# Vector pairs behind scalar pairs on VectorE, and refills in two groups, in the first edge stage of a graph network

## The diff under test

VectorE's four vector pairs become the first four of the twelve, and it makes them in one run right behind its scalar pairs instead of between the rounds; its ring has six buffers in place of four. The order of the twelve tiles (component `i`, half `k` of `x_v`, half `m` of `a_v`) is now `VQ`. The refills of `x_v` and `a_v` wait for the pairs that read that half instead of for all pairs, and count on two semaphores: `vector_spread` (`x_v` half 0, `a_v` 0 to 2) and `rest_spread` (`x_v` half 1, `a_v` 3). In the second edge stage two load semaphores become one.

```diff
-    SS, VV = "PPPPDDDDDDDDDDDD", "PDPPDPPDPPDP"
+    SS, VV = "PPPPDDDDDDDDDDDD", "DDDDPPPPPPPP"
...
-    NB = {"D": 4, "P": 4}
+    NB = {"D": 6, "P": 4}
+    VQ = [(i, k, m) for m in range(2) for k in range(2) for i in range(3)]
...
+        def last_of(e, wanted):
+
+            own = [v for v, x in zip(VQ, VV) if x == e]
+            return NS[e] + max([n + 1 for n, v in enumerate(own) if wanted(v)], default=0)
...
+                def pairs_made(c, wanted):
+
+                    wait_for(sp, made_d, (c - 1) * len(OF["D"]) + last_of("D", wanted), MOST)
+                    waits_alone(sp, T)
+                    wait_for(sp, made_p, (c - 1) * len(OF["P"]) + last_of("P", wanted), MOST)
+                    waits_alone(sp, T)
+
                 def spread_x_v(c, b, k):
 
-                    if k == 0:
-                        wait_for(sp, made_d, c * len(OF["D"]), MOST)
-                        waits_alone(sp, T)
-                        wait_for(sp, made_p, c * len(OF["P"]), MOST)
-                        waits_alone(sp, T)
+                    pairs_made(c, lambda v: v[1] == k)
                     wait_for(sp, y_used, 16 * (c - 1) + 8 * k + 8, MOST)
...
                 def spread_a_v(c, b, j):
 
+                    if j % 2 == 0:
+                        pairs_made(c, lambda v: v[2] == j // 2)
                     wait_for(sp, y_used, 16 * (c - 1) + 4 * j + 4, MOST)
...
                     if c:
+                        spread_a_v(*c, 3)
                         spread_x_v(*c, 1)
-                        spread_a_v(*c, 3)
                         clear(*c)
...
                         store_a_v(*n)
+                        spread_a_v(*n, 0)
+                        spread_a_v(*n, 1)
                         spread_x_v(*n, 0)
-                        for j in range(3):
-                            spread_a_v(*n, j)
+                        spread_a_v(*n, 2)
...
                 def pairs_vector(c, b, q):
-                    if OF["D"][NS["D"]] == len(SS) + q:
-                        dve.wait_ge(vector_spread, 288 * (c + 1))
+                    if q == 0:
+                        dve.wait_ge(vector_spread, 192 * (c + 1))
+                    if VQ[q][1] == 1 and VQ[q - 1][1] == 0:
+                        dve.wait_ge(rest_spread, 96 * (c + 1))
                     out = duo_buffer(dve, c, len(SS) + q)
...
                             if SS[q] == "D":
                                 pairs_scalar(*c, q)
+                        for q in range(len(VV)):
+                            if VV[q] == "D":
+                                pairs_vector(*c, q)
                     if n:
                         scale(*n)
                     for a in range(8):
-                        for q in VV_AT.get(a, ()):
-                            if c and VV[q] == "D":
-                                pairs_vector(*c, q)
```

More of the change, by code:

```diff
@@ L639, in stage_edges0 @@
          p2_made, msg_made, made_d, made_p, duo_summed, y_made, y_used, y_summed, u_copied, r_copied, same_made, added,
-         zeroed, agg_cleared, stored, scalar_spread, vector_spread) = (
+         zeroed, agg_cleared, stored, scalar_spread, vector_spread, rest_spread) = (
             sem("e0_" + n) for n in (
@@ L644, in stage_edges0 @@
                 "u_copied", "r_copied", "same_made", "added", "zeroed", "agg_cleared", "stored",
-                "scalar_spread", "vector_spread"))
+                "scalar_spread", "vector_spread", "rest_spread"))
         made = {"D": made_d, "P": made_p}
+        def last_of(e, wanted):
+            own = [v for v, x in zip(VQ, VV) if x == e]
+            return NS[e] + max([n + 1 for n, v in enumerate(own) if wanted(v)], default=0)
         def pipeline(eng, step):
@@ L708, in store_x @@
                     waits_alone(sp, T)
-                    wait_for(sp, vector_spread, 288 * (c - 1), MOST)
+                    wait_for(sp, vector_spread, 192 * (c - 1), MOST)
+                    waits_alone(sp, T)
+                    wait_for(sp, rest_spread, 96 * (c - 1), MOST)
                     waits_alone(sp, T)
@@ L739, in store_a_v @@
                     sp.dma_start(DR["a_v"][b], aT_v[:, :]).then_inc(stored, 16)
-                def spread_x_v(c, b, k):
-                    if k == 0:
-                        wait_for(sp, made_d, c * len(OF["D"]), MOST)
-                        waits_alone(sp, T)
-                        wait_for(sp, made_p, c * len(OF["P"]), MOST)
-                        waits_alone(sp, T)
+                def pairs_made(c, wanted):
+                    wait_for(sp, made_d, (c - 1) * len(OF["D"]) + last_of("D", wanted), MOST)
+                    waits_alone(sp, T)
+                    wait_for(sp, made_p, (c - 1) * len(OF["P"]) + last_of("P", wanted), MOST)
+                    waits_alone(sp, T)
+                def spread_x_v(c, b, k):
+                    pairs_made(c, lambda v: v[1] == k)
                     wait_for(sp, y_used, 16 * (c - 1) + 8 * k + 8, MOST)
@@ L751, in spread_x_v @@
                         at = 32 * i + 16 * k
-                        sp.dma_start(x_v[:, i, k, :], bcast(DR["x_v"][b, at:at + 16, :], 1, 8)).then_inc(vector_spread, 16)
+                        sp.dma_start(x_v[:, i, k, :], bcast(DR["x_v"][b, at:at + 16, :], 1, 8)).then_inc(
+                            rest_spread if k else vector_spread, 16)
                 def spread_a_v(c, b, j):
+                    if j % 2 == 0:
+                        pairs_made(c, lambda v: v[2] == j // 2)
                     wait_for(sp, y_used, 16 * (c - 1) + 4 * j + 4, MOST)
@@ L762, in spread_a_v @@
                         at = 32 * i + 8 * j
-                        sp.dma_start(a_v[:, i, j, :], bcast(DR["a_v"][b, at:at + 8, :], 0, 16)).then_inc(vector_spread, 16)
+                        sp.dma_start(a_v[:, i, j, :], bcast(DR["a_v"][b, at:at + 8, :], 0, 16)).then_inc(
+                            rest_spread if j == 3 else vector_spread, 16)
                 def step(o, c, n, n2):
@@ L768, in step @@
                     if c:
+                        spread_a_v(*c, 3)
                         spread_x_v(*c, 1)
-                        spread_a_v(*c, 3)
                         clear(*c)
-                    if c:
                         rows_of(*c)
@@ L814, in pairs_vector @@
                     if OF["P"][NS["P"]] == len(SS) + q:
-                        pool.wait_ge(vector_spread, 288 * (c + 1))
+                        pool.wait_ge(vector_spread, 192 * (c + 1))
+                        pool.wait_ge(rest_spread, 96 * (c + 1))
                     out = duo_buffer(pool, c, len(SS) + q)
-                    i, k, m = q // 4, q % 4 // 2, q % 2
+                    i, k, m = VQ[q]
                     nc.gpsimd.tensor_tensor(out[:, :, :], bcast(x_v[:, i, k, :], 1, 2), a_v[:, i, 2 * m:2 * m + 2, :],
@@ L1014, in sum_duo @@
                     else:
-                        v = q - len(SS)
-                        first = 32 + 4 * (v % 4 // 2) + 2 * (v % 2)
+                        _, k, m = VQ[q - len(SS)]
+                        first = 32 + 4 * k + 2 * m
                     for n in range(2):
@@ L1192, in stage_edges1 @@
         put = [sb(f"e1_put{b}", [P, TPG], I32) for b in range(GB)]
-        es_loaded = [sem(f"e1_es_loaded{b}") for b in range(GB)]
-        rows_loaded = [sem(f"e1_rows_loaded{b}") for b in range(GB)]
+        loaded = [sem(f"e1_loaded{b}") for b in range(GB)]
         gathered = [sem(f"e1_gathered{b}") for b in range(GB)]
@@ L1220, in load @@
                     sp.dma_start(es[b][:, :, :].rearrange("p t c -> p (t c)"),
-                                 es_v[:, bass.ds(g * (TPG * 64), TPG * 64)]).then_inc(es_loaded[b], 16)
+                                 es_v[:, bass.ds(g * (TPG * 64), TPG * 64)]).then_inc(loaded[b], 16)
                     sp.dma_start(rows[b][:, :, :].rearrange("p t q -> p (t q)"),
-                                 W["dst_rows"][bass.ds(g * (TPG * P), TPG * P)].partition_broadcast(NP)).then_inc(rows_loaded[b], 16)
+                                 W["dst_rows"][bass.ds(g * (TPG * P), TPG * P)].partition_broadcast(NP)).then_inc(loaded[b], 16)
                 in_turns(sp, NGR, GB, (load, 5, NGR))
@@ L1296, in compare @@
                     g = GB * turn + b
-                    dve.wait_ge(rows_loaded[b], 16 * (turn + 1))
+                    dve.wait_ge(loaded[b], 32 * (turn + 1))
                     if reused(turn):
@@ L1448, in turn_es @@
                     g = GB * turn + b
-                    pe.wait_ge(es_loaded[b], 16 * (turn + 1))
+                    pe.wait_ge(loaded[b], 32 * (turn + 1))
                     wait_for(pe, sums_copied, g - 3, NGR)
```

## The computation

```python
u0 = jnp.einsum('nu,nv,uvw->nw', xs, a0, Wu_ss) * INV64 + jnp.einsum('nui,nvi,uvw->nw', xv, a1, Wu_vv) * (INV_SQRT3 * INV32)
u1 = jnp.einsum('nu,nvi,uvw->nwi', xs, a1, Wu_sv) * INV_SQRT2048 + jnp.einsum('nui,nv,uvw->nwi', xv, a0, Wu_vs) * INV_SQRT2048
```

## Where the time went without the edit

| What | Value |
|---|---|
| Time, median of 3 | 5268.82 us (5267.54 to 5274.75) |
| Profiled execution: time / span | 5327.4 us / 5325.6 us |
| Busy in the span: TensorE / VectorE / GpSimd | 86% / 77% / 69% |
| 1600 to 2600 us, inside the stage: TensorE / VectorE / GpSimd busy | 927.14 / 889.50 / 765.05 us |
| same stretch: granted TensorE clock, DMA share, GB/s | 0.98, 0.71, 173 |
| VectorE, one tile of scalar pairs (line 874), whole span | mean 1216 ns |
| GpSimd, one tile of vector pairs (line 818), whole span | mean 3063 ns |
| VectorE, one `weigh` (line 909), whole span | mean 1705 to 1708 ns, 800 of them |

### Profiler output for the unedited kernel

How to read it: one execution, slowest core, us unless ns; L and a number is a source line. 1 busy time by engine, 2 the same in 40 slices (tenths; PEclk the granted TensorE clock), 3 DMA queues, 4 the chain that set the end, 5 groups by cost and what they waited for, 6 DMA issues and landing times. The chain is left out here.

```text
span 5325.6 us, 76760 instructions
## 1 busy us (share of the span) xinstructions
PE 4597.6 (86%) x23237; PEld 2115.3 (40%) x23237; DVE 4092.1 (77%) x6065; ACT 1521.2 (29%) x3266; POOL 3669.7 (69%) x2051
## 2 busy tenths in 40 slices
PE   4887799999999999999999999999947777776999
PEld 3664222222222222222222222222247766774666
DVE  3886788888888888888888888888834444445887
ACT  4554011111111111111111111111055665654775
POOL 1223677777787777777777777777567777774666
PEclk9777899999999999999999999999967777787999
DMA  6886776767777777777777777767533333336886
GB/s 182 291 291 203 176 178 173 184 167 180 176 176 173 173 173 173 173 173 173 173 173 173 173 173 173 177 173 174 129 62 61 60 63 60 60 47 228 309 309 226
DMA packets 621653, 901.00 MB, mean 169 GB/s; under 512 B 211383, under 2 KB 564898, under 8 KB 621567
## 3 DMA queue, kind: packets, MB, share of 16 engines
q1 hardware_dynamic: 403663, 813.16, 54.0%
q0 software_dynamic: 214400, 85.00, 11.2%
q10 hardware_dynamic: 3503, 1.79, 0.2%
HBM read 656.85 MB, written 241.31 MB: 169 GB/s over the span
## 5 line engine op out<-in xcount | busy, mean ns | idle before, releaser
L818 POOL TENSOR_TENSOR e_duoP<-e_x_v,e_a_v 128x1000 f32<-128x1000 f32 x400 | 1066.9, 3063 | 16.4 <-PE e_ps_u L1019 16.4
L1019 PE MATMUL e_ps_u<-e_duoD,t_w_pair 128*64 128x500 f32 x3200 | 808.9, 606 | 150.1 <-DVE e_duoD L882 146.2
L874 DVE TENSOR_TENSOR e_duoD<-e_x_s,e_a_s 128x1000 f32<-128x1000 f32 x600 | 704.6, 1216 | 162.8 <-PE e_ps_u L1019 151.6
L810 POOL TENSOR_TENSOR e_duoP<-e_x_s,e_a_s 128x1000 f32<-128x1000 f32 x200 | 489.0, 2450 | 391.6 <-PE e_ps_u L1019 368.5
L909 DVE TENSOR_TENSOR e_prod<-e_ps_y,e_a_v 128x1500 f32<-128x1500 f32 x400 | 683.4, 1708 | 90.9 <-PE e_ps_r L1076 87.9
L882 DVE TENSOR_TENSOR e_duoD<-e_x_v,e_a_v 128x1000 f32<-128x1000 f32 x200 | 743.6, 3718 | 0.0
L909 DVE TENSOR_TENSOR e_prod<-e_ps_y,e_x_v 128x1500 f32<-128x1500 f32 x400 | 681.9, 1705 | 0.0
L1019 PE MATMUL e_ps_u<-e_duoP,t_w_pair 128*64 128x500 f32 x2400 | 620.7, 610 | 22.1 <-POOL e_duoP L810 19.2
L833 POOL DMA_INDIRECT x<-e_total,e_put x200 | 432.6, 2163 | 266.0 <-DMA x<-e_total,e_put 112.2
L1065 PE MATMUL e_ps_y<-e_sT,t_w_vec 64*128 64x500 f32 x1600 | 450.5, 652 | 24.4 <-DVE e_prod L909 24.2
L1076 PE MATMUL e_ps_r<-e_prod,t_sum_x 128*32 128x500 f32 x2400 | 440.1, 626 | 30.7 <-DVE e_prod L909 30.4
(11 more groups left out here) (201 smaller groups left out, 7996.5 us busy)
## 6 DMA issues: line engine op xcount, KB each, us to landing
e_a_v<-a_v SPq DMA_DIRECT2D x600, 250.0 KB
e_a_s<-a_s SPq DMA_DIRECT2D x400, 250.0 KB
e_x_v<-x_v SPq DMA_DIRECT2D x300, 250.0 KB
e_x_s<-x_s SPq DMA_DIRECT2D x200, 250.0 KB
n_pre<-agg SPq DMA_DIRECT2D x49, 768.0 KB, 6.7
n_odd<-agg_odd SPq DMA_DIRECT2D x49, 768.0 KB, 7.6
agg<-e_zero SPq DMA_DIRECT2D x200, 187.5 KB
agg_odd<-e_zero SPq DMA_DIRECT2D x200, 187.5 KB
```

What stands on the lines that cost most here:

```text
L810: nc.gpsimd.tensor_tensor(out[:, :, :], bcast(x_s[:, k, :], 1, 2), a_s[:, 2 * m:2 * m + 2, :], ALU.mult).then_inc(made_p, 1)
L818: nc.gpsimd.tensor_tensor(out[:, :, :], bcast(x_v[:, i, k, :], 1, 2), a_v[:, i, 2 * m:2 * m + 2, :], ALU.mult).then_inc(made_p, 1)
L874: nc.vector.tensor_tensor(out[:, :, :], bcast(x_s[:, k, :], 1, 2), a_s[:, 2 * m:2 * m + 2, :], ALU.mult).then_inc(made_d, 1)
L1019: ins = nc.tensor.matmul(ps_u[half, 0:GE], T["w_pair"][:, first + n, :], x[:, n, :], start=(q == 0), stop=(q == len(BOTH) - 1))
```

## Timing with the edit

Faster: a run takes 5.9% less time than it did.

| | before | after |
|---|---|---|
| Time, median (range) | 5271.78 us (5267.54 to 5277.65, 4 runs) | 4965.16 us (4954.39 to 4968.9, 4 runs) |
| Ratio after / before | | 0.9411, 95% interval 0.9381 to 0.9441 |
| Profiled execution, span | 5325.6 us | 4962.6 us |

The kernel became faster by 306 us, or 6.1 us for each of the 50 groups. The profiled execution of the kernel before was itself some 55 us longer than the median of the timed runs, so the rows account for 363 us, 57 more than the timed runs show.

A forecast was written before the change was run, and what follows sets the result against it. TensorE was taken to bound the stage, busy 927 us in 1000. A mix of 5 us a group clean and 1 us with collision, 3.2 us or 160 us in all, gave about 5110 us, 8 in 10 between 5010 and 5215.

The forecast's parts named there:

- the collision that it mixed in: VectorE's last vector pair caught behind GpSimd's, ending at 2036.4 as before; later stands gone: gain 1 us a group, 50 us.
- VectorE waits for GpSimd, about 1 us of work behind it.: VectorE's vector pairs stand until GpSimd lets go of SBUF, then need 1 us; four stands cost VectorE some 10 us a group.
- Clean ... say 5 us a group, 250 us: Without collision, most of TensorE's 4.8 us idle and some 1.3 us of slow clock go: 5 us a group, 250 us.
- I take a mix of 3.2 us a group: Gain chosen between clean placement and last pair colliding: 3.2 us a group, 160 us, about 5110 us.
- VectorE's side of the race: Sixteen VectorE pairs at 1.2 us take 19 us from about 2010.7, ending near 2030 or 2031; last buffer freed at 2029.46.
- GpSimd's side: GpSimd's first vector pair starts at 2030.07, so VectorE's last pair just fits or collides.
- the way to slower that was named at 5340 us: Last vector pair caught every group, TensorE stands 6 us before its first product; 1.5 us more a group; slower 0.07.
- Refills and the merged semaphore: Refills of the vector tiles start earlier than before; the merged semaphore is worth nothing.
- The buffers: VectorE's last vector pair needs a buffer that TensorE frees at 2029.46; no separate gain was given.

## Review

### Why the prediction was right in its mechanism and wrong in its size

The main cause: in the kernel before, VectorE's four vector pairs of a group fell into GpSimd's products and stood until those ended, and TensorE stood behind them. The change makes all four, in 4.5 us, before GpSimd starts its own, and TensorE is busy 998.90 us of 1000 in place of 927.14. Shown by runs from both sides: the kernel before with GpSimd's vector products cut to 8 of 500 columns took 4995.75 us against 5259.53, and the kernel after with its four pairs put back between the rounds took 5517.99 us, with the pair's mean at 3446 ns in place of 1223.

The prediction said 5110 us, a gain of some 160 us; 306 were measured. About 90 us of the difference are the collision that it mixed in, and about 56 the size of its gain without one.

- **VectorE waits for GpSimd, about 1 us of work behind it.** Right. In the trace before, 185 of VectorE's 800 pairs took over 1.6 us, and every one of them ended 1.05 to 1.07 us behind the end of a GpSimd product. The Trainium skill, page "SBUF — State Buffer", section "Who interferes with whom", says that a VectorE instruction with two SBUF inputs contends with a GpSimd instruction that reads SBUF, that this is an exclusive lock, and that the order of issue decides who blocks. The traces agree: with VectorE's ring back at four buffers a pair waited for a 5.3 us run of GpSimd, while `weigh`, VectorE's product of weights in PSUM with a vector tile, has one input in SBUF and took 1.70 to 1.72 us in every one of 800 cases, 671 of them beside a GpSimd product.
- **"Clean ... say 5 us a group, 250 us".** The mechanism held, the term was too small. In the rows a group went from 66.1 to 59.0 us. Of the 7.1 us, 4.8 are the idle time, which all but went. TensorE's busy time fell from 61.3 (0.927 of 66.1) to 59.0 us (0.999 of 59.0) for the same work: 2.3 us where the prediction had 1.3, the products and weights that ran behind a stand at the lower clock. In the timed runs the sum is 6.1 us, or 306 us.
- **"I take a mix of 3.2 us a group", between 5 without and 1 with a collision of the last pair.** This is the step that failed, and without it the forecast would have been about 5019 us. The collision did not come: the last pair ends 2.4 us or more before GpSimd's start in every one of groups 6 to 45. VectorE's side of the race was judged well: its last pair was to start 18.3 us behind TensorE's first scalar sum of the group, and starts 18.5 us behind it. GpSimd's side was taken from the trace before, where its first vector pair starts 18.9 us behind that sum (2030.07 - 2011.20); after the change it is 22.3 in the group shown (2047.07 - 2024.81), 22.6 in the median.
- **Why GpSimd came later.** 1.8 us of it come with the new order of the sums. The rows are GpSimd's copy of the indices, with which it begins its gathers, and TensorE's first scalar sum, in four kernels: before, before with GpSimd's vector products cut, after, and after with the ring at four.

```profile
2010.05 0.20 POOL L795 COPY e_ends<-t_idx 125x8 int32 x1
2011.20 2.74 PE L1019 MATMUL e_ps_u<-e_duoP,t_w_pair 128*64 128x500 f32 x12
...
2046.93 0.20 POOL L795 COPY e_ends<-t_idx 125x8 int32 x1
2048.09 2.74 PE L1019 MATMUL e_ps_u<-e_duoP,t_w_pair 128*64 128x500 f32 x12
...
2024.81 2.73 PE L1037 MATMUL e_ps_u<-e_duoP,t_w_pair 128*64 128x500 f32 x12
2025.44 1.22 POOL L810 COPY e_ends<-t_idx 125x8 int32 x1
...
2060.72 2.73 PE L1037 MATMUL e_ps_u<-e_duoP,t_w_pair 128*64 128x500 f32 x12
2061.35 0.65 POOL L810 COPY e_ends<-t_idx 125x8 int32 x1
```

  With the old order the copy starts 1.15 us ahead of the sum, with the new one 0.63 us behind it, whether TensorE stands in that kernel (first and fourth) or does not (second and third). So it is not the gain itself that slowed GpSimd. The new order sums GpSimd's last four vector tiles as the last four of the twelve; their buffers come free later and closer together, and GpSimd makes its scalar pairs back to back (9.91 us for four) instead of one by one behind TensorE. The other 1.6 us in the group shown lie in the copy (0.20 to 1.22 us, and the first gather 1.0 us later behind its start) and in the eight gathers (15.9 to 16.8 us); what made these longer is not shown. The prediction did not ask what the new order does to GpSimd, so that the race was won with 2.6 us to spare is luck as far as its argument goes: at 18.9 us GpSimd would have started 0.4 us behind the start of the last pair (18.5), and with five buffers in the ring every such pair that started 0.8 us ahead was caught.
- **"With the collision ... 1 us a group, 50 us" of gain.** A lost race cost time instead. With five buffers, where the last pair alone is caught, TensorE stands 6.5 us and such a group takes 67.2 to 68.5 us against 66.1 before. With four buffers, where the third pair is caught and the fourth comes behind it, TensorE stands 7.6 us and the whole kernel took 5430.64 us against 5259.53. This is the way to slower that was named at 5340 us, and it was under-priced too. GpSimd's later start has a part in this as well: as an estimate, a start 1.8 us earlier would bring the caught group to 65.4 to 66.7 us, about level with before.
- **Refills and the merged semaphore.** The prediction gave them nothing. With the old order and waits of the refills the kernel took 4971.21 us, so they are not a cause. The merged semaphore was not tried alone.
- **The buffers** were credited only with letting the last pair start. That is their first part: four buffers took 5430.64 us (1.0321), four with GpSimd held back by one wait 5082.26 us (0.9563), six without it 4965.16 us (0.9411).

TensorE's clock was granted at 0.51 from 2038.3 to 2041.5 us of the kernel before, behind stands of 1.78 and 0.66 us, and at 0.53 behind the stand of 7.6 us; in the kernel after it is 1.00. With four buffers and GpSimd held back, stands of 1.58 and 0.50 us were followed by products at full speed (1.04 us for six), so not every stand costs clock.

```profile
2038.30:2041.50 3.20, 3.20 (x10) 0.62 (x10) 3.20 (x3) 0.00 (x0) 3.20 (x2) 0.51 0.94 269
```

The Trainium skill, page "TensorE: Matmul & The Clock Gate", section "What's actually happening", has the same two levels, 1.2 GHz idle and 2.4 GHz busy; the six products of 1.89 and 1.01 us agree.

### What to carry to other kernels

When a VectorE product of two SBUF tiles is much longer in one place than in another at the same shape, see where it ends: if always one work time behind a GpSimd run, move it to where GpSimd issues transfers or waits, or have VectorE read one input from PSUM, as `weigh` does here (1.70 to 1.72 us beside GpSimd or not). Such a placement is a race between two engines' programs, and losing it can cost more than it had before; give it slack (a deeper ring), or order it with a wait: with four buffers one wait took the ratio from 1.0321 to 0.9563. Price a removed stand of TensorE with the slow clock behind it, here half as much again. Before calling a collision likely, time the other engine anew under the new order of the work: ask which of its buffers now come free later.

### What the runs showed of the hardware that was not expected

- The loser can wait for more than one product. With four buffers a VectorE pair begun at 2012.32 us, 0.8 us before GpSimd's recorded start, still came behind both of GpSimd's products, and the next pair with it. These two are recorded with the second starting 0.8 us before the first ends. Where GpSimd's products are recorded end to start, at the opening of the stage, the engines take turns instead: in the kernel before from 548.57 us on, VectorE's pairs and GpSimd's alternate, each but VectorE's first taking 3.2 to 3.3 us, so GpSimd waits too.

```profile
548.52 10.82 DVE L874 TENSOR_TENSOR e_duoD<-e_x_s,e_a_s 128x1000 f32<-128x1000 f32 x4 [11.21 <-DMA e_a_s<-a_s]
548.57 12.95 POOL L810 TENSOR_TENSOR e_duoP<-e_x_s,e_a_s 128x1000 f32<-128x1000 f32 x4 [17.65 <-DMA e_a_s<-a_s]
```

- In the race with five buffers 0.8 us ahead of GpSimd's recorded start lost and 2.4 us won. GpSimd's recorded starts are rough, so where exactly the limit lies stays open.
- A small comparison can carry the wait: `same`, of 500 columns, went from 0.76 to 2.97 us. TensorE does not wait for it, since it has GpSimd's scalar pairs to sum. It is not free in the race: VectorE starts its pairs 1.7 us behind TensorE's first scalar sum (2026.55 - 2024.81), where it was 0.5 us ahead before.
